# Values spread on GpSimd instead of stored with ones, a reordered SyncE queue, and a last stage written out with Wo two blocks ahead

**Profiler page.** The page is one execution under the profiler, slowest core; times in us unless marked ns, Lnnn a source line. Parts: engine busy times, 40 slices in busy tenths (PEclk is TensorE's granted clock), DMA queues, the critical chain, the costliest instruction groups (busy, mean ns, idle before and its releaser), DMA issues. The chain is left out here.

```text
span 2878.9 us, 65522 instructions
## 1 busy us (share of the span) xinstructions
PE 2811.3 (98%) x26880; PEld 1283.4 (45%) x26880; DVE 2597.8 (90%) x2708; ACT 2407.9 (84%) x4424; POOL 484.5 (17%) x494
## 2 busy tenths in 40 slices
PE   8989999999999999999999999999999999999987
PEld 5544344444444444444444444444444444445665
DVE  1359999999999999999999999999999999965776
ACT  2218899999999999999999999999999999995443
POOL 3000111111111111111111111111111111013443
PEclk9999999999999999999999999999999999999999
DMA  6666333333333333333333333333333333233441
GB/s 196 205 210 200 109 98 95 99 101 100 102 102 100 100 101 104 103 103 102 98 100 102 92 101 99 101 99 103 102 100 100 103 103 104 85 100 111 123 133 50
DMA packets 210334, 319.40 MB, mean 111 GB/s; under 512 B 32832, under 2 KB 141888, under 8 KB 201568
## 3 DMA queue, kind: packets, MB, share of 16 engines
q1 hardware_dynamic: 210048, 315.39, 36.0%
HBM read 204.68 MB, written 111.15 MB: 110 GB/s over the span
## 5 line engine op out<-in xcount | busy, mean ns | idle before, releaser
L628 DVE TENSOR_REDUCE b_chunk_max<-pair 128x1 f32<-128x1024 f32 x2048 | 2363.4, 1216 | 49.2 <-PE pair L501 40.8
L592 ACT ACTIVATE b_probs<-pair 128x512 f32<-128x512 f32 x4096 | 2217.2, 595 | 162.0 <-PE pair L518 45.3
L529 PE MATMUL pair<-b_probs,b_v 128*32 128x256 f32 x16384 | 1310.4, 391 | 5.0
L518 PE MATMUL pair<-b_q,b_k 54*128 54x512 f32 x4096 | 1258.7, 538 | 4.9 <-issue 4.7
L501 PE MATMUL pair<-b_k,b_q 54*128 54x512 bf16 x4096 | 796.4, 387 | 12.2 <-DVE b_chunk_max L628 11.3
L518 PEld LDWEIGHTS pair<-b_q,b_k 54*128 54x128 f32 x4096 | 666.3, 190 | 31.5 <-issue 14.4
L501 PEld LDWEIGHTS pair<-b_k,b_q 54*128 54x128 bf16 x4096 | 194.7, 92 | 854.2 <-issue 836.4
L529 PEld LDWEIGHTS pair<-b_probs,b_v 128*32 128x32 f32 x16384 | 324.4, 108 | 518.5 <-issue 272.6
L678 POOL TENSOR_TENSOR b_neg_parts<-b_neg_max,b_zeros 128x16 fp32r<-128x16 f32 x64 | 14.2, 222 | 2073.2 <-DVE b_neg_max L617 2073.2
L1050 ACT ACTIVATE b_probs<-pair,c_b_col 128x512 f32<-128x512 f32 x128 | 77.5, 686 | 61.4 <-PE pair L1011 60.2
L245 DVE TENSOR_TENSOR a_v<-pair,a_bv_rows 128x256 f32<-128x256 f32 x64 | 24.0, 418 | 92.2 <-PE pair L203 79.3
(11 more groups left out here) (52 smaller groups left out, 879.7 us busy)
## 6 DMA issues: line engine op xcount, KB each, us to landing
fine_parts<-b_fine SPq DMA_DIRECT2D x64, 512.0 KB, 13.2
b_k<-fine_parts SPq DMA_DIRECT2D x128, 256.0 KB
rows<-a_full SPq DMA_DIRECT2D x16, 1024.0 KB
b_row<-rows SPq DMA_DIRECT2D x64, 256.0 KB, 12.2
coarse_parts<-b_coarse SPq DMA_DIRECT2D x64, 256.0 KB, 8.7
v_rows<-a_v SPq DMA_DIRECT2D x4, 4096.0 KB, 24.2
b_q<-coarse_parts SPq DMA_DIRECT2D x128, 128.0 KB
b_k<-coarse_parts SPq DMA_DIRECT2D x128, 128.0 KB
```

The costliest lines, as they stand in the source:

```text
L518: nc.tensor.matmul(banks[bank_of[head, b]], exact(k2[par][a:a + R2, t * P:(t + 1) * P]), exact(q2[par][a:a + R2, j // 2 * N:(j // 2 + 1) * ...
L529: last = nc.tensor.matmul(banks[out_bank[head]][32 * j:32 * j + VW, half * VH:(half + 1) * VH], v2[head % 2][:, t * VW:(t + 1) * VW], prob ...
L592: nc.scalar.activation(probs[:, t % PR, j * N:(j + 1) * N], banks[bank_of[head, b]], ACT.Exp).then_inc(block_read, 1)
L628: nc.vector.tensor_reduce(chunk_max[head % 2][:, c:c + 1], scores1[c % 2][:, :], AX.X, ALU.max).then_inc(chunk_read, 1)
```

**Starting point.**

| | before |
|---|---|
| median of three runs | 2878.74 us |
| profiled execution | 2880.74 us |
| its span | 2878.9 us |
| TensorE matmul busy | 2811.3 us, 98% |
| VectorE busy | 2597.8 us, 90% |
| ScalarE busy | 2407.9 us, 84% |
| GpSimd busy | 484.5 us, 17% |
| DMA | 319.40 MB, mean 111 GB/s |

**Computes.**

```python
Q, K, V = [(x @ W + b).reshape(B, S, H, Hd) for W, b in ((Wq, bq), (Wk, bk), (Wv, bv))]
scores = einsum('bqhd,bkhd->bhqk', Q, K) * Hd ** -0.5 + slopes[h] * (k - q)
out = einsum('bhqk,bkhd->bqhd', softmax(scores), V).reshape(B, S, D)
y = layernorm(x + out @ Wo + bo)
h = gelu(y @ U1 @ V1 + b1)
return layernorm(y + h @ U2 @ V2 + b2)
```

**Patch.**

- The values are stored and loaded without the ones, at half the bytes, from two tiles instead of one. GpSimd adds zero to them to spread them into tiles whose ones were set once at the start.
- In SyncE's queue the first head's first-pass loads come later; the store of batch 1's values and the load of batch 3's x come earlier.
- The last stage has no loop. Wo's products for a block come in two halves, two blocks ahead; those of blocks 0 and 1 run in the last head (after steps 7 and 10 instead of block 0 alone after step 9). VectorE and GpSimd take their work in another order, and the reciprocals of the last batch are made in the second period instead of ahead of the stage.

```diff
-        v_sb = sb("v", [P, H, NT, VW])
+        v_sb = [sb(f"v{i}", [P, H, NT, HD]) for i in range(2)]
...
             sp.wait_ge(v_ready, (b + 1) * VG)
-            sp.wait_ge(ones_set, 1)
             sp.dma_start(v_rows[b * H:(b + 1) * H, :, :].rearrange("h p n -> p h n"),
-                         v_sb[:, :, :, :].rearrange("p h t w -> p h (t w)")).then_inc(v_stored, 16)
+                         v_sb[b % 2][:, :, :, :].rearrange("p h t d -> p h (t d)")).then_inc(v_stored, 16)
...
-                if b > 0:
-
-                    dve.wait_ge(v_stored, 16 * b)
+                if b > 1:
+
+                    dve.wait_ge(v_stored, 16 * (b - 1))
...
-    LOADS1, LOADS2, LOADSM = 12, 13, 4
-    PROJECT_AT, TURN_BLOCK_AT = 9, 14
+    LOADS1, LOADS2, LOADSM = 12, 12, 4
+    PROJECT_AT, TURN_BLOCK_AT = (7, 10), 14
...
-                    sp.dma_start(v2[head % 2][:, :], v_rows[head]).then_inc(done, 16)
+                    if head >= 2:
+                        sp.wait_ge(v_spread, head - 1)
+                    sp.dma_start(v_room[head % 2][:, :], v_rows[head]).then_inc(v_in[head % 2], 16)
...
-                sp.wait_ge(ones_set, 8)
+                sp.wait_ge(ones_set, 10)
                 store_parts(0)
                 first_phase["store_values"](sp, 0)
-                load_pass1(0)
                 first_phase["load_next_x"](sp, 2)
                 load_rows(2)
                 store_parts(1)
+                load_pass1(0)
                 load_pass1(1)
                 first_phase["store_rows"](sp, 1)
+                first_phase["store_values"](sp, 1)
+                first_phase["load_next_x"](sp, 3)
                 sp.wait_ge(ramps_in, 32)
                 load_pass2(0)
                 store_parts(2)
                 load_rows(3)
-                first_phase["store_values"](sp, 1)
-                first_phase["load_next_x"](sp, 3)
+                first_phase["store_rows"](sp, 2)
                 load_pass2(1)
-                first_phase["store_rows"](sp, 2)
...
+                        if t == 0:
+                            pe.wait_ge(v_spread, head + 1)
...
+                def spread_values(head):
+
+                    def by_tile(tile, width):
+                        return tile.rearrange("p (t w) -> p t w", w=width)
+
+                    pool.wait_ge(v_in[head % 2], 16 * (head // 2 + 1))
+                    if head >= 2:
+                        pool.wait_ge(half_added, halves_added(head - 2, NT - 1, 1))
+                    nc.gpsimd.tensor_tensor(by_tile(v2[head % 2][:, :], VW)[:, :, 0:HD], by_tile(v_room[head % 2][:, :], HD),
+                                            by_tile(zeros[:, 0:NT * HD], HD), ALU.add).then_inc(v_spread, 1)
...
-                for operand in (*q1, *k1, *q2, *k2):
+                for operand in (*q1, *k1, *q2, *k2, *v2):
...
+                    spread_values(head + 1)
                     split_max(head + 1)
...
+    def project(pe, n, half):
+
+        if half == 0:
+            pe.wait_ge(divided, n + 1)
+        if n >= 3:
+
+            pe.wait_ge(res_made, 2 * (n - 3) + half + 1)
+        elif n > 0:
+            pe.wait_ge(x_added, n)
...
+    def take_stats(dve, which, src, n):
 
         for t in range(RT):
             nc.vector.bn_stats(stats[which][:, t, :], src[:, t, :]).then_inc(stat_made[which], 1)
-        dve.wait_ge(stat_made[which], count(b, j, RT))
-        dve.sem_inc(stat_seen, 1)
+        dve.wait_ge(stat_made[which], (n + 1) * RT)
         for t in range(RT):
             last = nc.vector.bn_aggr(mean_var[which][:, t, :], stats[which][:, t, :])
         last.then_inc(var_made[which], 1)
-        dve.wait_ge(rstd_made[which], count(b, j))
-        dve.wait_ge(var_made[which], count(b, j))
+
+    def normalize(dve, which, src, dst, n, done):
+
+        dve.wait_ge(rstd_made[which], n + 1)
         for t in range(RT):
             last = nc.vector.tensor_scalar(dst[:, t, :], src[:, t, :], mean_var[which][:, t, 0:1],
                                            rstd[which][:, t:t + 1], ALU.subtract, ALU.mult)
         last.then_inc(done, 1)
...
+    def add_x(dve, n):
+        dve.wait_ge(bo_added, n + 1)
+        dve.wait_ge(projected, 2 * (n + 1))
+        rows = x_sb[n % NB][:, :, :].rearrange("p t d -> p (t d)")
         nc.vector.tensor_tensor(rows, rows_ps[:, :], rows, ALU.add).then_inc(x_added, 1)
-        dve.wait_ge(x_added, count(b, j, start=1))
-
-        norm(dve, 0, x_sb[j % NB], y_sb[j % 2], b, j, y_made)
-
-    def rstd_of(pool, which, b, j):
-
-        pool.wait_ge(var_made[which], count(b, j))
+        dve.wait_ge(x_added, n + 1)
+        take_stats(dve, 0, x_sb[n % NB], n)
+
+    def make_y(dve, n):
+        if n >= 2:
+
+            dve.wait_ge(b2_added, n - 1)
+            dve.wait_ge(turned, n - 1)
+        normalize(dve, 0, x_sb[n % NB], y_sb[n % 2], n, y_made)
+
+    def add_ffn(dve, n):
+        dve.wait_ge(b2_added, n + 1)
+        if n > 0:
+
+            dve.wait_ge(o_made, n)
+        for i, cols in enumerate((slice(0, N), slice(N, 2 * N))):
+            dve.wait_ge(ffn_made, 2 * n + i + 1)
+            nc.vector.tensor_tensor(res[:, :, :].rearrange("p t d -> p (t d)")[:, cols], rows_ps[:, cols],
+                                    y_b2[n % 2][:, :, :].rearrange("p t d -> p (t d)")[:, cols],
+                                    ALU.add).then_inc(res_made, 1)
+        dve.wait_ge(res_made, 2 * (n + 1))
+        take_stats(dve, 1, res, n)
+
+    def make_o(dve, n):
+        if n >= 2:
+
+            dve.wait_ge(stored[n % 2], 16 * (n // 2))
+        normalize(dve, 1, res, o_sb[n % 2], n, o_made)
...
-                    if ahead >= 1:
-                        project(pe, b, j + 1)
-                    pe.wait_ge(low1_copied, count(b, j, start=1))
...
+                for n in range(LAST + 1):
+                    lower(n)
+                    if n + 2 <= LAST:
+                        project(pe, n + 2, 0)
+                    pe.wait_ge(low1_copied, n + 1)
+                    for f in range(FB // 2):
+                        widen(n, f)
+                    if n + 2 <= LAST:
+                        project(pe, n + 2, 1)
+                    for f in range(FB // 2, FB):
+                        widen(n, f)
+                    narrow(n)
+                    if n + 1 <= LAST:
+                        turn(pe, n + 1)
+                    raise_rows(n)
 
...
-                    if ahead >= 1:
-                        first_norm(dve, b, j + 1)
-                    else:
-
-                        dve.wait_ge(o_made, count(b, j - 1))
-                    if ahead >= 2:
-                        divide(dve, b, j + 2)
-                    dve.wait_ge(b2_added, count(b, j))
-                    for i, cols in enumerate((slice(0, N), slice(N, 2 * N))):
-                        dve.wait_ge(ffn_made, count(b, j, 2, start=2) - (1 - i))
-                        nc.vector.tensor_tensor(res[:, :, :].rearrange("p t d -> p (t d)")[:, cols], rows_ps[:, cols],
-                                                y_b2[j % 2][:, :, :].rearrange("p t d -> p (t d)")[:, cols],
-                                                ALU.add).then_inc(res_made, 1)
-                    dve.wait_ge(res_made, count(b, j, 2, start=4))
-
-                    dve.wait_ge(stored[j % 2], parity_count(b, j, 16))
-                    norm(dve, 1, res, o_sb[j % 2], b, j, o_made)
-
-                dve.wait_ge(sums_in, 32)
-                nc.vector.reciprocal(last_recip[:, :], last_sums[:, :]).then_inc(recip_made, 1)
-                run_blocks(dve, period)
+                for n in range(LAST + 2):
+                    if n > 0:
+                        add_ffn(dve, n - 1)
+                    if n + 1 <= LAST:
+                        make_y(dve, n + 1)
+                    if n > 0:
+                        make_o(dve, n - 1)
+                    if n + 2 <= LAST:
+                        add_x(dve, n + 2)
+                    if n + 3 <= LAST:
+                        divide(dve, n + 3)
+                    if n == 1:
+                        dve.wait_ge(sums_in, 32)
+                        nc.vector.reciprocal(last_recip[:, :], last_sums[:, :]).then_inc(recip_made, 1)
 
             @block.gpsimd
             def _(pool):
-                def period(b, j, ahead):
-                    if ahead >= 1:
-                        after_first_norm(pool, b, j + 1)
-                    rstd_of(pool, 1, b, j)
-                    if ahead >= 2:
-                        add_bo(pool, b, j + 2)
-
-                run_blocks(pool, period)
+                for n in range(LAST + 2):
+                    if n > 0:
+                        rstd_of(pool, 1, n - 1)
+                    if n + 1 <= LAST:
+                        add_b2(pool, n + 1)
+                    if n + 2 <= LAST:
+                        rstd_of(pool, 0, n + 2)
+                    if n + 3 <= LAST:
+                        add_bo(pool, n + 3)
```

(135 more changed lines are left out.)

86 lines of the change are left out of this document (32 added, 54 removed).

**Estimate beforehand.** Attention was taken as paced by VectorE and left unchanged; waits in the projections (12 us) and the last stage with its entry (16 and 3 us, 19 us) were to go: 12 + 19 = 31 us, so 2848 us, between 2837 and 2863.

**After the run.** Change in run time: -1.2%.

The changed kernel takes 2846.45 us (median of four runs, 2843.13 to 2851.03) against 2878.95 us of the kernel before in the same runs (2877.51 to 2880.23). The ratio is 0.9884, with a 95% interval of 0.9871 to 0.9896. The profiled execution is the fastest of the four: it took 2843.13 us, its span is 2841.3 us, so the two profiles differ by 37.6 us where the medians differ by 32.5 us.

What follows compares the result with a forecast made beforehand.

Steps and rivals of the forecast that it cites:

- The two places that it named: Places on the path: the projections, 12 us, and the last stage with its entry, 19 us.
- The projections, forecast 12 us: Projections: VectorE's 12.90 us wait for the value store, TensorE's 10.75 us behind it and the slow clock go; 12 us.
- the second value tile: Projections: two value tiles end VectorE's 12.90 us wait for the store of the previous batch's values.
- Attention, forecast zero: Attention: VectorE's maxima keep their 1.16 us pace; spreading goes on GpSimd, 17% busy; nothing counted.
- The last stage, forecast 16 us in 15 blocks: Last stage: earlier Wo and half projections save 1.1 us in each of 15 blocks, 16 us.
- the 0.5 us for the turned copy: Last stage: TensorE waits about 0.5 us a block for the turned copy, and this wait stays.
- its four terms: Last-stage block: TensorE's own work about 14.7 us; waits of 1.30 us for y, about 0.5 us for turned copy, 0.56 us for GELU.
- The entry of the last stage, forecast 3 us: Entry of the last stage: 3 us more saved, where the late reciprocal stands behind the first blocks.
- the late reciprocal: Entry of the last stage: a 3.35 us reciprocal said to stand behind the first blocks; 3 us to gain there.
- The Wo products moved into the last head, forecast neutral: Last head: the moved projection costs there what it saves later, since TensorE and ScalarE are both full.
- The rival, VectorE as the limit of the last stage and the projections' gain lost again, 2897 us: Last stage: VectorE limits, block 17.5 us; late loads return the projections' 12 us; 2897 us; slower by over 0.2%: chance 0.04.

**Why the prediction was right, and which of its terms were wrong.**

The forecast was 2848 us, a gain of 31 us, and the measured time 2846.45 us, a gain of 32.5 us. The two places that it named are where the gain is, but how near the total came is in part luck. The two profiles differ by 37.6 us, 6.6 us more than forecast: the projections gave 2.4 us more, the last stage with the end of the last head 6.2 us more (25.2 instead of 19 us) and attention 2.0 us less. The medians differ by less because the profiled execution after the change is the fastest of four that spread over 8 us.

**Main cause.** About two thirds of the gain comes from the last stage. With only the last stage changed the kernel took 2856.73 us, 23.6 us less; with only the values and the queue changed it took 2868.72 us, 11.6 us less. In the last stage TensorE is now never idle in an ordinary block, which takes 14.52 us where it took 16.3 us: Wo's products come two blocks ahead, so that y is there when its turn comes, and their second half fills the wait for GELU. The other third is a wait for a store in the projections that is gone.

**The projections, forecast 12 us: right in size, loose in its cause.** The prediction said that VectorE's wait of 12.90 us for the store of the previous batch's values, TensorE's 10.75 us behind it and the slow clock around it would go, and with them 12 us. With only the values and the queue changed the kernel gained 11.6 us. In the two profiles the projections are 14.4 us shorter, and 2.0 us go back in attention. The granted clock of 140 to 160 us, after TensorE's stop, was 0.74, and of the next 20 us 0.92; it is 1.00 in both now. The prediction named the second value tile as what ends the wait. With stores of half the size it is one of two sufficient measures: with a single tile and the new queue the kernel took 2845.08 us, with two tiles and the old queue 2847.68 us, and neither had a wait for the store of values. The new queue suffices because it issues the store at about 104 us instead of 137 us. The smaller transfers do most of it already: with two tiles and the old queue the store was issued 4.7 us earlier than before and landed at about 144 us, where the large one landed at 154 us and the values were due at 141 to 142 us. With one tile that leaves a wait of about 2 us of the 12.90 us, by estimate; no run shows it. The old queue, though, lets ScalarE stand for 8.68 us ahead of batch 3's q, for a store of rows that is issued late, and starts attention 4.7 us later.

**Attention, forecast zero: right for the rate, wrong for the order.** VectorE's maxima take 1217 ns beside the spreading as they took 1216 ns without it, and a stretch of 30 of them 34.69 us against 34.70 us. But the prediction looked only at how loaded GpSimd was. The program gives it its work in one order: at the start of attention it waits 41.9 us for the load of the third head's values, the split of the maxima stands behind that, and VectorE, which sets the pace, stands 9.24 us. TensorE stands 8.78 us behind it, and the granted clock of the 10 us after that (284 to 294 us) is 0.70. With the split put ahead of the spreading this stall is gone, the profile's last reduction of maxima comes 5.4 us earlier and the kernel took 2839.51 us, though the intervals of the two ratios overlap (0.9849 to 0.9882 against 0.9871 to 0.9896). Since the kernel before lost some 7 us near the same place to late loads, the net loss is only 2.0 us, which is why the total hardly shows the missed term.

**The last stage, forecast 16 us in 15 blocks: right in its mechanism, undersized.** The prediction took 14.7 us as TensorE's own work, added 0.5 us of waiting for the turned copy of y that was to stay, and so had a block of 16.27 us save 1.1 us. An ordinary block saves 1.80 us. With Wo two blocks ahead but in one piece a block takes 15.24 us and the kernel 2853.64 us: so 1.08 us come from y being ready in time, with the new order of VectorE's and GpSimd's work, and 0.72 us from the halves. The term that failed is the 0.5 us for the turned copy, which was never a wait of TensorE's products. It is a wait of the weight loads: they stand 0.45 us a block for the copy in the kernel before (5.9 us in 13 blocks) and 0.44 us in the changed one (4.8 us in 11), while the products of the block before still run. The rows of the kernel before, two of TensorE's products around the copy, show no idle time:

```profile
2840.18 1.13 PE L1032 MATMUL pair<-c_v,c_low 64*128 64x256 f32 x8
2841.36 1.08 PE L1000 MATMUL pair<-c_yT,c_u 128*64 128x256 f32 x8
```

The second starts 0.05 us after the first ends, and 0.04 us after it in the changed kernel. So the block of 16.27 us that the prediction measured had only two waits in it, 0.94 us for y and 0.56 us for GELU, and both went. (Its 1.30 us for y lie ahead of that block, and its four terms, 14.7 + 1.30 + 0.5 + 0.56 us, add up to 17.06 us.) That is 1.50 us; the other 0.25 us come from shorter rows of TensorE's own work, above all the product that stood behind the wait for GELU (2.29 us before, 2.00 us now).

**The entry of the last stage, forecast 3 us: wrong.** The prediction took the late reciprocal (3.35 us on VectorE) as standing in front of the first blocks. But it ran beside TensorE's first Wo products and held nothing up. With the old last stage and only the values and the queue changed, the first block took 15.20 us with the reciprocal in its old place, less than an ordinary one, and had no wait for y. That the kernel before took 16.88 us for it comes with a granted clock of 0.79 in its first 8 us, where it was 1.00 in the other run. The block in which the reciprocal now runs takes 15.15 us, 0.63 us over an ordinary one. Nothing was won by moving it.

**The Wo products moved into the last head, forecast neutral: right.** From the last reduction of maxima to the last stage it takes longer: that stretch grew by 4.2 us (56.1 to 60.3 us: 3.69 us of products and 1.28 us of wait ahead of them, less a shorter change of stage). The block before the last, which has no products of Wo left, takes 12.13 us, and so saves 16.27 - 12.13 = 4.1 us. The sum of the last stage closes: 14 blocks x 1.80 us + 4.1 us = 29.3 us, of 29.4 us measured (the first block's 0.56 us over an ordinary one before and the third's 0.63 us now nearly cancel).

**The rival, VectorE as the limit of the last stage and the projections' gain lost again, 2897 us: its contention came, its price didn't.** The output's normalization does run beside GpSimd's addition of b2 and takes 3.34 us, where an undisturbed one takes 1.38 us. But VectorE still waits 2.34 us in each ordinary block for TensorE's last product, so it had the room. Nor did late loads take back the projections' gain: attention starts 14.4 us earlier.

What is left open: the runs of one kernel differ by up to 8 us after the change and by 3 us before it (2843.13 to 2851.03 us against 2877.51 to 2880.23 us in the same session). The mean granted clock falls as the time rises in the four executions after the change: 0.997 at 2843.13 us, 0.996 at 2844.76 us, 0.995 at 2848.15 us and 0.993 at 2851.03 us. No experiment looked for the cause.

**What to carry to other kernels.**

Work that is moved to a lightly loaded engine must be judged by its place in that engine's order as well as by its duration: ask what it waits for and what stands behind it. Before a buffer is doubled, look when the transfer that frees it is issued and how many bytes it moves; an earlier place in an in-order queue may be all that is needed. Before a wait is counted, look whose it is: a wait of the weight loads under running products costs nothing. In a stage that is bound by the chain between engines, as this last stage was, producing the input of a block one block earlier pays until one engine has no idle time left, and from there the only gains are in that engine's own work.

**What the runs showed that was not expected.**

VectorE and GpSimd block each other in both directions in the last stage. One of the four output normalizations of a block takes up to 2445 ns instead of 402 ns (the median) while GpSimd adds b2. The other way round, GpSimd's small addition of epsilon takes 1.09 us instead of 0.20 us when it meets VectorE's division, whose inputs are both in SBUF (timeline of an ordinary block after the change, start us and us):

```profile
2702.93 1.19 DVE L865 TENSOR_TENSOR c_raw<-c_raw,c_rcp 128x1024 f32<-128x1024 f32 x1
2703.09 1.09 POOL L922 TENSOR_TENSOR c_var_eps<-c_mean_var,c_eps 128x4 f32<-128x4 f32 x1 [4.18 <-DVE c_mean_var L874]
...
2711.08 2.35 POOL L937 TENSOR_TENSOR c_y_b<-c_y,c_b_rows 128x1024 f32<-128x1024 f32 x1
2711.21 3.34 DVE L881 TENSOR_SCALAR c_o<-c_res,c_mean_var,c_rstd 128x256 f32<-128x256 f32 x4 [0.34 <-POOL c_rstd L925]
```

In each pair the second to start ends with the first or just after it. VectorE's division ends at 2704.12 us and GpSimd's addition of epsilon at 2704.18 us. GpSimd's addition of b2 ends at 2713.43 us and the first of the four normalizations, 2.37 us long, at 2713.58 us; the other three take 0.40 us each. The Trainium skill, page "SBUF — State Buffer", section "SBUF: two separate sides", states this as a rule: whichever of the two engines starts first holds the port pair that they share for its whole instruction, and on VectorE's side this concerns an operation in a 2-port perf mode or, against a GpSimd operation that reads SBUF, one with two SBUF inputs. By that rule, the first pair of rows agrees, as the division has two SBUF inputs. The normalization has one input tensor, so it falls under the rule only in a 2-port perf mode, and no row shows in which mode it ran; its times agree. The maxima of attention read PSUM and have one input; their 1217 ns beside GpSimd agree as well.
